# Attention over channels: T and y in two banks, tiled steps in every second slot, the deviation in two powers

## The diff under test

- T and y of an element are one step each. Even t goes to bank bz, odd t to by; for odd t the product of row group q is put in column group q xor 1. Weights of odd t, bias rows of the Gram matrix and the columns of x in HBM are permuted to fit. The Gram product's last column of odd t is a matmul of its own.
- Statistics move to bx (acc for element 1), as do bias row, `a` and weights into bx or by; `xc` has two buffers.
- `PE_AT` puts the side steps in slots 1, 3, 5, 7, 9, 11, 13, 15. T of b + 2 comes at slot 15 of element b and is read by VectorE in slots 0 to 3 of b + 1; GpSimd splits it and SyncE stacks it there. y is of b - 1, in one step.
- VectorE's maxima run two slots ahead (`LEAD`) instead of one.
- The power of 12 columns is one of 4 columns ahead of the bias product, and one of 8 later.
- At the start the rows of element 1 are loaded and summed earlier, sums of element 2 before the first score; at the end Wo is scaled ahead and the last store is in three.

```diff
-LEAD = 1
+LEAD = 2
-PE_AT = dict(sums_last=1, y01=2, a=3, gram=4, y23=6, variance=7, weights=8, t01=10, sum_rows=11, t23=12,
-             mean=14)
-DVE_AT = dict(invert_last=0, acc=2, a=4, gram=5, trace=6, variance=8, y23=8, weights=9, t01=11, groups=12,
-              t23=13, mean=15)
-ACT_AT = dict(y01=4)
+PE_AT = dict(sums2=1, sums3=3, gram=5, a=6, sums0=7, variance=9, sums1=9, weights=11, rows=11, y=13, mean=13, t=15)
+DVE_AT = dict(tb=0, t0=0, t1=1, t2=2, t3=3, invert3=1, acc=5, invert0=4, gram=6, a=7, trace=8, invert1=8,
+              variance=10, weights=12, groups=12, invert2=13, y=14, mean=15)
+ACT_AT = dict(y=14)
...
             load_rows(0)
-            sp.wait_ge(xs_loaded[0], 16)
             load_rows(1)
-            sp.wait_ge(part_mm, 1)
+            sp.wait_ge(mean_done, 1)
             load_rows(2)
...
-            stack_up(1)
-            load_cols(1)
             for b in range(B):
                 if b + 4 < B:
                     load_rows(b + 4)
-                if b + 2 < B:
-                    load_cols(b + 2)
-                if b >= 2:
-                    store(b - 2)
-                if b + 2 < B:
-                    stack_up(b + 2)
-            store(B - 2)
+                if b + 1 < B:
+                    load_cols(b + 1)
+                    stack_up(b + 1)
+                if b > 0:
+                    store(b - 1)
...
-                for i in range(2):
+                for t in range(T):
                     for q in range(Q):
-                        rows = slice(C * q, C * q + C)
-                        mm = nc.tensor.matmul(dst[rows, CH * i:CH * i + CH], gnorm[rows, first + i, :],
-                                              wk_sb[rows, :], start=True, stop=True)
+                        place = q ^ t % 2
+                        mm = nc.tensor.matmul((bz, by)[t % 2][C * place:C * place + C, CH * (t // 2):CH * (t // 2) + CH],
+                                              gnorm[C * q:C * q + C, t, :], wk_sb[C * q:C * q + C, :],
+                                              start=True, stop=True)
...
+                for t in ts_of(k):
+                    at = 0 if k >= B - 1 else S * (t // 2)
                     for q in range(Q):
...
+                        out = q ^ t % 2
+                        mm = nc.tensor.matmul(pair_banks(k)[t % 2][C * out:C * out + C, at:at + S],
+                                              wf[C * q:C * q + C, t, :], xT[C * q:C * q + C, j, t, :],
                                               start=True, stop=True)
...
+                for t in (1, 3):
+                    for ch in range(SC):
+                        for q in range(Q):
+                            mm = nc.tensor.matmul(stat_bank(j)[C * q:C * q + C, (C + 1) * t + C:(C + 1) * (t + 1)],
+                                                  xc[:, j % 2, ch, Q * t + (q ^ 1), 0:C],
+                                                  xc[:, j % 2, ch, Q * t + (q ^ 1), C:C + 1],
                                                   start=(ch == 0), stop=(ch == SC - 1))
...
-                nc.gpsimd.tensor_tensor(rs[:, :], vare[:, :], power[:, :], ALU.pow).then_inc(rs_done, 1)
+                nc.gpsimd.tensor_tensor(rs[:, :], vare[:, j, 0:T], power[:, 0:T], ALU.pow).then_inc(rs_done, 1)
...
+                nc.gpsimd.tensor_tensor(rs_all[:, :], vare[:, j, T:12], power[:, :], ALU.pow).then_inc(rs_all_done, 1)
...
             for b in range(B):
-                if b == 0:
-                    parts_1 = 1
-                    centre_rows(2)
-                    parts(parts_1, 0, 3)
-                    parts(parts_1, 3, 2)
-                elif b + 2 < B:
+                if b + 2 < B:
                     centre_rows(b + 2)
+                if b + 1 < B:
+                    parts(b + 1, 0, 3)
+                    parts(b + 1, 3, 2)
                 if b + 2 < B:
                     diagonal(b + 2)
                 if b > 0:
                     scale_wo(b - 1)
                 if b + 2 < B:
+                    deviations(b + 2)
                     normalise(b + 2)
-                    deviations(b + 2)
-                    coefficients(b + 2)
-                    parts(b + 2, 0, 3)
-                    parts(b + 2, 3, 2)
+                coefficients(b)
+            scaled_wo_last()
             scale_wo(B - 1)
```

More of the change, by code:

```diff
@@ L92, in build @@
         rows_all = sb("rows_all", [P, 1])
-        power = sb("power", [P, 12])
         xs = sb("xs", [P, B, SC, M, C])
         xT = sb("xT", [P, B, T, S])
-        xc = sb("xc", [P, SC, M, C + 1])
+        xc = sb("xc", [P, 2, SC, M, C + 1])
         part = sb("part", [P, G // 2])
@@ L105, in build @@
         trace = sb("trace", [P, T])
-        vare = sb("vare", [P, 12])
+        vare = sb("vare", [P, B, 12])
+        power = sb("power", [P, 8])
         rs2 = sb("rs2", [P, T])
-        rs = sb("rs", [P, 12])
+        rs = sb("rs", [P, T])
+        rs_all = sb("rs_all", [P, 8])
         coef = sb("coef", [P, B, 2, M])
@@ L200, in build @@
         ws_done = sem("ws_done")
+        woR_done = sem("woR_done")
         w_mm = sem("w_mm")
@@ L217, in build, with stat_bank, pair_banks, out_bank @@
         diag_m = k_sb[:, DIAG:DIAG + C]
-        pick_m = k_sb[:, PICK:PICK + M]
+        pick_m = k_sb[:, PICK:PICK + 2 * M].rearrange("p (k m) -> p k m", k=2)
         own_m = k_sb[:, OWN:OWN + Q]
+        def stat_bank(j):
+            return acc if j == 1 else bx
+        def pair_banks(k):
+            return (s_bank[0], s_bank[1]) if k == B else (bz, by)
+        def out_bank(k):
+            return bx if k == B else by
         def element_of(k):
@@ L274, in store @@
             def store(j):
-                sp.wait_ge(y01_read, j + 1)
-                sp.wait_ge(y23_read, j + 1)
+                sp.wait_ge(y_even_read, j + 1)
+                sp.wait_ge(y_odd_read, j + 1)
                 sp.dma_start(y_cols[j], yb[:, yb_of(j), :, :]).then_inc(y_stored[j % 2], 16)
             load_rows(0)
-            sp.wait_ge(xs_loaded[0], 16)
             load_rows(1)
-            sp.wait_ge(part_mm, 1)
+            sp.wait_ge(mean_done, 1)
             load_rows(2)
             sp.wait_ge(hi_done, 1)
-            for q in range(Q):
+            high(0, 0, range(0, 2), first_stacked[0])
+            bias_high(sp, 0)
+            for q in range(1, Q):
                 high(0, q, range(0, 2), first_stacked[q])
@@ L325, in sum_rows @@
                 pe.wait_ge(xs_loaded[j], 16)
-                after(pe, vare_done, j)
+                if j >= 2:
+                    pe.wait_ge(vare_done, 1 if j == 2 else j)
                 for ch in range(SC):
@@ L329, in sum_rows @@
                         k = 2 * ch + hf
-                        mm = nc.tensor.matmul(bx[C * k:C * k + C, 0:CH], ones[:, :],
+                        mm = nc.tensor.matmul(stat_bank(j)[C * k:C * k + C, 0:CH], ones[:, :],
                                               xs[:, j, ch, 8 * hf:8 * hf + 8, :].rearrange("p m c -> p (m c)"),
@@ L365, in variance, with t_product @@
                                           start=True, stop=True)
                 mm.then_inc(var_mm, 1)
-            def t_product(j, first, done, dst=bz):
+            def t_product(j):
                 pe.wait_ge(gnorm_done, j + 1)
[L370 to L376, removed]
-                for i in range(2):
-                    for q in range(Q):
-                        rows = slice(C * q, C * q + C)
-                        mm = nc.tensor.matmul(dst[rows, CH * i:CH * i + CH], gnorm[rows, first + i, :],
-                                              wk_sb[rows, :], start=True, stop=True)
-                mm.then_inc(done, 1)
@@ L384, in tb_product @@
-            def tb_product(j):
-                pe.wait_ge(sblk_done, j + 1)
-                after(pe, tb_done, j)
-                after(pe, beff_done, j - 2)
-                nc.tensor.matmul(by[0:2 * M, 0:CH], sblk[:, :, :, :].rearrange("p k q t -> p (k q t)"), wk_sb[:, :],
+                if j == 1:
+                    pe.wait_ge(t01_done, 1)
+                    pe.wait_ge(t23_done, 1)
+                elif j >= 3:
+                    pe.wait_ge(y_even_read, j - 2)
+                    pe.wait_ge(y_odd_read, j - 2)
+                else:
+                    after(pe, t23_done, j)
@@ L425, in a_columns @@
                 pe.wait_ge(acc_read, k + 1)
-                pe.wait_ge(tb_done, min(k + 3, B))
-                after(pe, beff_done, k)
+                if k < B:
+                    pe.wait_ge(t23_done, min(k + 2, B))
+                    after(pe, y_odd_read, min(k, B - 1))
+                    after(pe, beff_done, k)
+                else:
+                    pe.wait_ge(tb_done, B)
                 ms = slice(Q * ts_of(k)[0], Q * (ts_of(k)[-1] + 1))
                 for h in range(HC):
-                    mm = nc.tensor.matmul(by[:, M * h + ms.start:M * h + ms.stop], a_sb[:, P * h:P * h + P],
```

(234 more changed lines are left out.)

206 lines of the change are left out of this document (103 added, 103 removed).

## The program it belongs to

```python
n = group_norm(x)                        # 8 groups over M, per batch element; no weights
Q, K, V = (einsum('oc,bscm->bsom', W, n) + b for each of q, k, v)     # 256 outputs each
QK = Qp @ Kt                             # per (b, m): 256 x 256, summed over s
A  = softmax(QK, axis=-1)
out = einsum('bmcC,bmsC->bsCm', A, Vp)
x = x + einsum('oc,bscm->bsom', Wo, out) + bo
```

## Baseline

| | us |
|---|---|
| time, median of 2 runs | 201.94 (200.88 to 202.99) |
| profiled execution's own time / its span | 200.65 / 198.7 |
| TensorE busy (matmul), share of the span | 168.9, 85% |
| VectorE busy | 130.6, 66% |
| ScalarE busy | 129.2, 65% |
| GpSimd busy | 98.4, 50% |
| from issue to landing, stack copies of 128 KB, median | 4.9 |
| 96 to 118 us: TensorE / VectorE / ScalarE / GpSimd busy, of 22 | 20.16 / 16.48 / 17.83 / 14.64 |
| 30 to 52 us: the same | 16.06 / 12.43 / 11.28 / 10.39 |
| granted clock in 30 to 52, 52 to 74, 74 to 180 us, share of full | 0.77, 0.84, 1.00 |

### Its profile

The page is one execution under the profiler, slowest core; times in us unless marked ns, Lnnn a source line. Parts: engine busy times, 40 slices in busy tenths (PEclk is TensorE's granted clock), DMA queues, the critical chain, the costliest instruction groups (busy, mean ns, idle before and its releaser), DMA issues.

```text
span 198.7 us, 6286 instructions
## 1 busy us (share of the span) xinstructions
PE 168.9 (85%) x2356; PEld 92.0 (46%) x2356; DVE 130.6 (66%) x317; ACT 129.2 (65%) x531; POOL 98.4 (50%) x135
## 2 busy tenths in 40 slices
PE   8876699646979898989898989898988798899853
PEld 7654654331445444553455345544553344345430
DVE  3239359361685687768786778677867779688531
ACT  2000056661397849974997599759975999999710
POOL 1358362953575657475747584758375440040200
PEclk9999879965885999999999999999999999999995
DMA  3802861099669706890589059805970594002031
GB/s 111 286 15 50 223 225 45 5 176 223 249 106 203 233 3 106 194 316 36 90 207 321 34 85 223 228 15 79 228 231 10 78 225 134 0 3 106 5 158 56
DMA packets 10140, 26.43 MB, mean 133 GB/s; under 512 B 2715, under 2 KB 3454, under 8 KB 10110
## 3 DMA queue, kind: packets, MB, share of 16 engines
q1 hardware_dynamic: 8478, 25.25, 49.1%
q10 hardware_dynamic: 1632, 0.77, 1.4%
HBM read 8.85 MB, written 4.19 MB: 66 GB/s over the span
## 4 chain that ended last, share of the span: by engine, by line
POOL 34%; issue 25%; PE 17%; ACT 8%; DVE 7%; SPq 3%; DMA 3%; POOLq 1%; DVEq 0%
ACT e_sb L815 8%; POOL rs L900 7%; POOL t_parts L934 7%; POOL xc L879 6%; POOL ws L951 5%; POOL t_parts L932 4%; DVE t_sb L602 3%; DMA stack<-t_parts 3%; PE bz L380 3%; PE bz L467 3%; PE s_bank L322 2%; PE s_bank L400 2%; PE acc L419 2%; SPq L246 2%; PE by L388 2%
## 5 line engine op out<-in xcount | busy, mean ns | idle before, releaser
L815 ACT ACTIVATE e_sb<-s_bank,negmax 128x256 f32<-128x256 f32 x256 | 117.8, 496 | 52.8 <-DVE negmax L615 52.8
L615 DVE TENSOR_REDUCE negmax<-s_bank 128x2 f32<-128x512 f32 x128 | 83.5, 679 | 5.5 <-PE s_bank L400 5.2
L400 PE MATMUL s_bank<-stack,wq_st 99*128 99x512 f32 x128 | 62.0, 505 | 7.3 <-ACT e_sb L815 7.1
L815 ACT ACTIVATION_READ_ACCUMULATOR e_sb<-s_bank,negmax 128x1 f32 x256 | 58.2, 227 | 0.0
L400 PEld LDWEIGHTS s_bank<-stack,wq_st 99*128 99x128 f32 x128 | 24.9, 200 | 39.8 <-issue 39.0
L419 PE MATMUL acc<-e_sb,recip 128*32 128x256 f32 x512 | 35.1, 393 | 0.1
L879 POOL TENSOR_TENSOR xc<-xs,nm 128x512 f32<-128x512 f32 x15 | 16.9, 1148 | 11.8 <-DVE nm L576 11.8
L934 POOL TENSOR_TENSOR t_parts<-t_sb,t_parts 128x768 fp32r<-128x768 f32 (+1 forms) x14 | 21.7, 1551 | 1.1
L419 PEld LDWEIGHTS acc<-e_sb,recip 128*32 128x32 f32 x512 | 13.5, 110 | 14.4 <-issue 8.4
L900 POOL TENSOR_TENSOR rs<-vare,power 128x12 f32<-128x12 f32 x8 | 18.3, 2283 | 3.1 <-DVE vare L592 3.1
L932 POOL CAST t_parts<-t_sb 128x768 fp32r<-128x768 f32 (+1 forms) x14 | 10.1, 720 | 17.1 <-DVE t_sb L602 11.8
(11 more groups left out here) (75 smaller groups left out, 154.5 us busy)
## 6 DMA issues: line engine op xcount, KB each, us to landing
stack<-t_parts SPq DMA_DIRECT2D x28, 256.0 KB, 4.8
stack<-t_parts SPq DMA_DIRECT2D x36, 128.0 KB, 4.9
xs<-x_rows SPq DMA_DIRECT2D x8, 512.0 KB, 4.6
xT<-x_cols SPq DMA_DIRECT2D x8, 512.0 KB, 5.6
y_cols<-yb SPq DMA_DIRECT2D x7, 512.0 KB, 3.6
y_cols<-yb SPq DMA_DIRECT2D x2, 256.0 KB, 2.0
stack<-t_parts ACTq DMA_DIRECT2D x4, 64.0 KB, 3.6
stack<-t_parts SPq DMA_DIRECT2D x4, 64.0 KB, 2.0
```

Source lines behind the costliest of these rows:

```text
L400: nc.tensor.matmul(s_bank[q][:, :], wq_st[:, P * h:P * h + P], stack[:, b % 2, q, 2 * tt:2 * tt + 2, :].rearrange("p t n -> p (t n)"), sta ...
L615: nc.vector.tensor_reduce(negmax[:, n % NS, :], s_bank[n % NS][:, :].rearrange("p (i n) -> p i n", i=2), op=ALU.max, axis=AX.X, negate=Tru ...
L815: last = nc.scalar.activation(e_sb[:, s, i, :], s_bank[q][:, CH * i:CH * i + CH], ACT.Exp, bias=negmax[:, q, i:i + 1], accum_out=rowsum[:, ...
```

## A guess before measuring

The prediction took the loop through the stack's copies, 20 to 22 us an element, as the bound, eating what TensorE gives up. From 201.9 us, less 5 for start and end, plus 0.6, it gave 197.5 us, range 188 to 208.

## On the chip

The edit cost 6.2% of the run time.

| | before | after |
|---|---|---|
| time, median | 201.86 us (10 runs) | 213.76 us (11 runs) |
| ratio to before, 95% interval | | 1.0624 (1.0585 to 1.0664) |
| profiled execution's own time / its span | 200.65 / 198.7 us | 212.83 / 210.9 us |
| mean granted clock of TensorE, share of full | 0.937 | 0.831 |
| from one bias product to the next, T of 2 to T of 7, mean of five | 20.6 us | 22.5 us |

A forecast was written before the change was run, and what follows sets the result against it.

The forecast's parts named there:

- a loop of 20.1 us an element: From one T through the stack's copies to the next T: put at 20 to 22 us, costing six elements 0 to 12 us.
- The path from T to the landing of the first low copy: Reads 2.2 us, parts 0.9 + 1.83 + 0.6, first high to first low copy 5.3, landing 4.9: some 15.7 us.
- What stands behind it: Behind the first score of slot 13: scores, y, mean, T and bias, 4.4 us with tiles side by side, 6.4 without.
- Crossed tiles run side by side: T and y each fall from two steps of 1.07 us to little more than one, saving about 2 us an element.
- The way to a slower kernel: Crossed tiles run one after another and the copy loop is 22 us: 209 us; slower given chance 0.23.
- Power, lead and slots: Shorter power ahead of the bias product (2.28 us, 0.75 idle); lead and fuller slots take most of 0.65 us more idling.
- The added Gram column: Extra matmul for the Gram product's last column of odd t: costs some 0.3 us an element.
- the 17 us that the prediction gave for TensorE's work alone: Time of an element after all savings and the added Gram column, before counting the loop of stack copies.
- The start: Shorter powers, an earlier third mean and element 1's stack some 2 us sooner: together about 4 us gained.
- The end: Kernel's end, behind the last element: about 1 us gained.

## Review

### Why the prediction was wrong

Forecast were 197.5 us, 188 to 208, from a loop of 20.1 us an element; measured were 213.76 us, with 22.5 us an element. The main cause of the slowdown is that the change makes T of an element (Gram matrix times Wk, from which its scores are computed) just before the element ahead of it. So the copies of T's parts into `stack` come to lie in a loop with TensorE: the first score of each element waits 2.8 us and more for a copy. Behind this wait TensorE's granted clock is half, 7.3 us long, on the very steps that lead to the next T. With the wait filled by matmuls on zeros, and nothing else altered, the kernel took 197.6 us at a clock of 0.94, and the 7.28 us behind the wait became 4.21. With the same copies issued in another order, which takes the wait of the first score away, it took 180.9 us.

- **The path from T to the landing of the first low copy: right.** It was put at 15.7 us, from reads, parts, queue and landing; the trace has 15.5.
- **What stands behind it: the step that failed.** Scores, y, mean, T and bias were put at 4.4 us, at the full clock, since the kernel before ran at full clock in the stretch that was read. They took 7.28 us at a granted clock of 0.53, and 4.21 us once the clock was held. The forecast saw that TensorE would wait for the copies, and priced the wait, not what comes behind it. The trace before had the pattern: in 30 to 52 us, with TensorE idle for a quarter of the time, the clock was 0.77. The step was 2.9 us longer than put and the path before it 0.2 us shorter, in an element of 22.9 us; over five elements the mean is 22.5, and this is the missing 2.4 us an element, or 14 us in six. With the clock held, the kernel came to 19.7 us an element and 197.6 us, near the forecast; that the two meet within 0.1 us is luck, since the element was 0.4 us shorter than forecast. On the Trainium skill's page "TensorE: Matmul & The Clock Gate", the part "HAM oscillation — how this bites in real kernels" describes the same thing: a wait for DMA between short bursts of matmuls, behind which each burst starts at the lower clock. This trace agrees in what follows a wait, with 0.53 behind 2.84 us of idling; its bursts are not short, some 20 us of work stand between two waits.
- **Crossed tiles run side by side: right.** The 16 products of T, in both banks, take 1.02 us at full clock, where the two halves took 1.07 us each before; the straight form of the same step takes 1.86. In the changed kernel it took 1.9 us all the same, because of the clock, and so looked as if nothing was gained. The Trainium skill's page "TensorE: Matmul & The Clock Gate", section "Why this matters for your kernels", states that row and column tiles compose, with a bank for each row tile and a slice of partitions for each column tile; the two forms measured here agree that tiles compose. Here two banks were enough for the four row tiles; the four tiles that share a bank lie in different column groups.
- **The way to a slower kernel had nearly the right sum for the wrong reason.** It foresaw 209 us if the crossed tiles ran one after another, 1 us above the range's own end. They did not; half clock doubled the same steps.
- **Power, lead and slots: right in kind, hidden here.** The power ahead of the bias product fell from 2.28 to 1.02 us and the bias product's 0.75 us of waiting went; so did the waits for ScalarE, 0.65 us an element. The added Gram column took 0.2 us, put at 0.3. All of it lies in TensorE's work of slots 0 to 12, behind which it now idles. With the copies reordered an element took 17.2 us, near the 17 us that the prediction gave for TensorE's work alone; no run took the parts of this sum one by one.
- **The start: right in size.** Some 4 us were gained by the first score of element 1. The end was put 1 us shorter and came 1.1 us longer; part of element 7 ran at the low clock.

### What to carry to other kernels

Before work is moved later, so that a buffer or a slot is saved, add up the loop that it closes: from the producer through copies and landing to the first consumer, and on to the next producer in each engine's own order. If that loop is longer than the work of the busiest engine, that engine will wait in every round. Where it is TensorE, look in the trace for stretches behind a wait at a lower clock, and add what they lose: here 2.8 us of waiting cost 3.1 us more. And within a group of copies issue first what the first consumer needs: the order of ten copies alone was worth some 15% of this kernel's time.

### What the runs showed of the hardware

Two sets of four 32x32 tiles, straight into one bank and crossed (row group q, column group q xor 1) into another, ran side by side: 16 products of 256 columns in 1.02 us, 1.86 when the second set is straight. With matmuls on zeros, 22 records in 2.6 us, and 0.83 us of idling behind them the granted clock stayed at 1.00 through a wait that otherwise ended in 7.3 us at half. The length of one wait does not tell alone whether the clock falls: in the kernel with reordered copies TensorE went on at 1.00 behind a wait of 1.68 us at 132 us, and at 0.63 for the 4.6 us behind one of 1.35 us at 150 us. The changed kernel's busy share of 80% hid the half clock: of its 169.6 us of busy TensorE a good part was at half speed, and the same instructions with the copies reordered summed to 152.4 us.
